# Gathered rows in six tiles instead of five, and a chunk's edge attributes in four transfers instead of one

### Which function is being tuned?

```python
h = relu(layernorm(x))                       # every node
xs, xv = split(h[dst])                       # 64 scalars, 32 vectors of 3, gathered per edge
es, ev = split(edge_attr)                    # 8 scalars, 8 vectors of 3, per edge
s1 = einsum('ea,eb,abc->ec',   xs, es, W1);  s2 = einsum('eai,ebi,abc->ec', xv, ev, W2)
v1 = einsum('ea,ebi,abc->eci', xs, ev, W3);  v2 = einsum('eai,eb,abc->eci', xv, es, W4)
messages = concat(s1 + s2, v1 + v2) @ Wm + bm     # scales left out
agg = segment_sum(messages, src, 50000)      # added up per node
out = x + h + concat(h, agg) @ Wu + bu
```

### Which lines change?

`NXG` becomes 6: POOL gathers six chunks ahead before the first scatter, and chunk k + 6 beside the scatters of chunk k. The load of the attributes becomes four loads, one per kind, each of 4,096 bytes on each partition, with a semaphore of its own. For a chunk k of 2 or more, kind 0 waits for 5 products of chunk k - 2, kind 1 for all 7, kind 2 for one product of chunk k - 1 as well and kind 3 for two. On DVE, `p_s` now waits for kind 0 alone, and each `p_v` for the further kind that it reads.

```diff
-NXG = 5
+NXG = 6
...
-        attr_in = [sem(f"attr_in{s}") for s in range(2)]
+        attr_in = [[sem(f"attr_in{s}_{kind}") for kind in range(4)] for s in range(2)]
...
-                if k >= 2:
-                    sp.wait_ge(product, STEPS * (k - 1))
-                sp.dma_start(attr[:, s].rearrange("p k j e -> p (k j e)"),
-                             attr_t[k].unsqueeze(0).broadcast_to([MUL1, 4, 8 * CHUNK])).then_inc(attr_in[s], 16)
+                for kind in range(4):
+                    if k >= 2:
+                        sp.wait_ge(product, STEPS * (k - 2) + (5, 7, 8, 9)[kind])
+                    sp.dma_start(attr[:, s, kind].rearrange("p j e -> p (j e)"),
+                                 attr_t[k, :, 2 * CHUNK * kind:2 * CHUNK * (kind + 1)].unsqueeze(0).broadcast_to([MUL1, 4, 2 * CHUNK])
+                                 ).then_inc(attr_in[s][kind], 16)
...
-                    dve.wait_ge(attr_in[s], 16 * (k // 2 + 1))
+                    dve.wait_ge(attr_in[s][0], 16 * (k // 2 + 1))
...
                     for i in range(3):
                         dve.wait_ge(v_fill, 3 * k + i + 1)
+                        dve.wait_ge(attr_in[s][1 + i], 16 * (k // 2 + 1))
```

### Where does the old version spend its time?

The page is one execution under the profiler, slowest core; times in us unless marked ns, Lnnn a source line. Parts: engine busy times, 40 slices in busy tenths (PEclk is TensorE's granted clock), DMA queues, the critical chain, the costliest instruction groups (busy, mean ns, idle before and its releaser), DMA issues.

```text
span 1124.9 us, 21116 instructions
## 1 busy us (share of the span) xinstructions
PE 1008.3 (90%) x7970; PEld 720.8 (64%) x7970; DVE 904.9 (80%) x1390; ACT 784.0 (70%) x1730; POOL 728.9 (65%) x741
## 2 busy tenths in 40 slices
PE   4999999999769999998988998899888889899981
PEld 4799999999736666555655556556545556555551
DVE  6567777777479999997988898888888897898960
ACT  4788888888547777676766676767665667677651
POOL 3567777777754765767655775746656657766654
PEclk9999999999969999998998999999999998999996
DMA  8799999998765766767665766566576566667722
GB/s 297 247 336 352 352 353 350 352 350 306 268 244 159 198 207 210 190 191 215 197 203 142 209 194 206 145 201 176 159 207 197 144 195 180 175 201 211 201 28 26
DMA packets 75185, 246.80 MB, mean 219 GB/s; under 512 B 11022, under 2 KB 40494, under 8 KB 68812
## 3 DMA queue, kind: packets, MB, share of 16 engines
q1 hardware_dynamic: 37356, 213.15, 51.2%
q0 software_dynamic: 37728, 32.30, 19.1%
HBM read 165.19 MB, written 80.22 MB: 218 GB/s over the span
## 4 chain that ended last, share of the span: by engine, by line
PE 34%; DMA 32%; POOL 22%; issue 9%; DVE 1%; ACT 1%; SPq 0%; POOLq 0%; DVEq 0%; ACTq 0%
DMA out<-msg,row_i 29%; PE psum L262 19%; POOL out L694 17%; PE psum L250 5%; POOL xg L688 5%; PE psum L346 3%; PE psum L297 2%; DMA xg<-h_rows,dst_all 2%; PE psum L383 1%; DMA attr<-attr_t 1%; PE psum L367 1%; DMA prod<-x 1%; DVE prod L668 1%; PE psum L373 1%; PE psum L330 1%
## 5 line engine op out<-in xcount | busy, mean ns | idle before, releaser
L694 POOL DMA_INDIRECT out<-msg,row_i x196 | 317.9, 1622 | 233.2 <-DMA out<-msg,row_i 169.7
L668 DVE TENSOR_TENSOR prod<-psum,attr 128x2048 f32<-128x2048 f32 x147 | 331.8, 2284 | 37.1 <-PE psum L297 32.2
L346 PE MATMUL psum<-prod,w_sb 128*32 128x512 f32 x1372 | 304.8, 595 | 0.4 <-DVE prod L677 0.4
L688 POOL DMA_INDIRECT xg<-h_rows,dst_all x196 | 208.0, 1061 | 61.2 <-issue 59.4
L262 PE MATMUL psum<-prod 128*128 128x160 f32 x1568 | 236.5, 305 | 2.0 <-DVE prod L590 2.0
L262 PEld LDWEIGHTS psum<-prod 128*128 128x128 f32 x1568 | 219.3, 193 | 6.5 <-DVE prod L590 2.4
L425 ACT ACTIVATE prod<-prod,nbias,rstd 128x160 f32<-128x160 f32 x392 | 171.6, 511 | 35.0 <-POOL nbias L715 35.0
L346 PEld LDWEIGHTS psum<-prod,w_sb 128*32 128x32 f32 x1372 | 79.9, 110 | 152.7 <-issue 139.7
L677 DVE TENSOR_TENSOR prod<-psum,attr 128x3072 f32<-128x3072 f32 x49 | 164.1, 3349 | 0.0
L660 DVE TENSOR_TENSOR prod<-psum,attr 128x2048 f32<-128x2048 f32 x49 | 111.9, 2284 | 53.8 <-issue 53.7
L617 DVE TENSOR_TENSOR prod<-psum,prod 128x320 f32<-128x320 f32 x196 | 86.2, 478 | 81.1 <-POOL prod L722 67.1
(11 more groups left out here) (75 smaller groups left out, 1545.5 us busy)
## 6 DMA issues: line engine op xcount, KB each, us to landing
attr<-attr_t SPq DMA_DIRECT2D x49, 2048.0 KB, 9.1
prod<-x SPq DMA_DIRECT2D x48, 640.0 KB, 6.1
h_rows<-prod SPq DMA_DIRECT2D x48, 640.0 KB, 4.4
out<-prod SPq DMA_DIRECT2D x48, 640.0 KB, 4.8
src_row<-src_rows SPq DMA_DIRECT2D x49, 256.0 KB
xg<-h_rows,dst_all POOLq DMA_INDIRECT x196, 4.4
out<-msg,row_i POOLq DMA_INDIRECT x196
prod<-wu_top_blocks SPq DMA_DIRECT2D x1, 640.0 KB, 6.6
```

Of the source, the lines that this page charges most:

```text
L346: mm = nc.tensor.matmul(bank[4][64 * h:64 * h + 32, :], w[:, 32 * h:32 * h + 32], p, start=(m == 0), stop=(m == 6))
L668: nc.vector.tensor_tensor(p_v[s][:, i], bank[far + i % 2].unsqueeze(1).unsqueeze(1).broadcast_to([P, 2, 2, CHUNK]), attr[:, s, 0:2 + i:1 + ...
L688: nc.gpsimd.indirect_dma_start(out=xg[:, k % NXG, t], out_offset=None, in_=h_rows, in_offset=bass.IndirectOffsetOnAxis(ap=dst_all[:, TPC * ...
L694: nc.gpsimd.indirect_dma_start(out=out, out_offset=bass.IndirectOffsetOnAxis(ap=row_i[:, k % NMSG, t:t + 1], axis=0), in_=msg[:, k % NMSG, ...
```

### How long did it take before?

| | |
|---|---|
| three runs | 1130.12, 1137.18, 1145.76 us |
| the profiled execution | 1126.74 us |
| its span, first to last instruction | 1124.9 us |
| PE busy | 1008.3 us (90%) |
| DVE busy | 904.9 us (80%) |
| ACT busy | 784.0 us (70%) |
| POOL busy | 728.9 us (65%) |
| hardware DMA queue (all loads and stores of SP) | 213.15 MB in 37,356 packets, 51.2% of 16 DMA engines |
| software DMA queue (all gathers and scatters of POOL) | 32.30 MB in 37,728 packets, 19.1% |

### What did the forecast say?

POOL's late-landing scatters, behind attribute loads, were taken to hold back the edge stage. From 1126.74 us, -71.4 for chunks 2 to 48 and -6 at the end gave 1049.3; +4.6 residue and +5 for slower runs gave 1059, range 1043 to 1116.

### What happened to the run time?

Run time went down by 5.8%.

| | before | after |
|---|---|---|
| median of four runs | 1135.56 us | 1073.28 us |
| runs | 1130.12 to 1145.76 | 1068.45 to 1094.12 |
| ratio, 95% interval | | 0.9424 [0.9352, 0.9497] |
| the profiled execution, its span | 1126.74, 1124.9 | 1094.12, 1092.3 |

The forecast was 1059 us with a range of 1043 to 1116. The kernel before took from 1094 to 1160 us over the chips on which it ran, so each ratio is taken against runs of it made beside the kernel in question.

A forecast was written before the change was run, and what follows sets the result against it.

The forecast's parts named there:

- the diagnosis: Edge stage: POOL's scatters land late behind 16 KB attribute rows, up to 5.0 us a pair; POOL waits 3.46 us a chunk.
- the second rival: Same bytes, same waits: scatter waiting stays 3.46 us a chunk and only the sixth tile counts; 1111 or 1116 us, chance 0.16.
- 4 KB packets at 0.16 to 0.175 us: Attribute loads: time per 4 KB packet, so eight on an engine make 1.3 to 1.4 us per kind; upper end 0.63.
- One for one, or in one piece: DMA queues: load and scatter rows alternate singly, 1.8 us waiting a chunk; or a kind's eight rows pass together, 1.1.
- Waits of 1.8 us a chunk: POOL's scatter waiting instead of 3.46, the middle of 0 to 3.6; POOL then needs 14.5 us a chunk against 14.27.
- the first rival: Between: scatter waits of 2.0 to 3.2 us a chunk, POOL still decides in part; 1075 to 1105 us, chance 0.12.
- Lateness up to 21.8 us is then free: POOL's lateness costs nothing up to 13.5 + 8.3 us, so waits up to 2.0 us a chunk are free.
- -6 us at the end: Last scatters began at 1110.74 though `row_i` was ready at 1103.62; POOL on time gains 7.1, counted as 6.
- The sixth tile: Gathered rows: allows one more chunk of POOL lateness, 14.27 us at most, counted as 8.3 us because of `msg`.
- The next limit is `msg`: After the sixth tile, the three `msg` tiles limit POOL's lateness, with 8.3 us left there.
- Edits at no cost: SP's three more DMAs a chunk, the later `src_row` load and three new DVE waits: taken as 0 us.
- the slower rival: Both pairs of every chunk wait 2.78 us, 5.56 a chunk, POOL at 18.3 us a chunk; 1207 us, chance 0.06.

The follow-up runs named there:

- the best version: Changed kernel with five tiles, its four loads also released by counts POOL writes after each scatter pair: 1047.94 us, 0.9352 of the kernel before.
- the halves of the partitions: Changed kernel with five tiles, attributes in two loads of 64 partitions each with 16 KB rows, at seven and nine products: 1173.0 us, 1.0458 of the kernel before.

### Why was the prediction right, and where it was not?

The median lies in the range and 14 us above the forecast, and the diagnosis was right. That it came so near owes something to luck. The sum gave 1049.3 us for the profiled execution, and that took 1094.1. The 5 us added for runs slower than the profiled one had the wrong sign here: the median lies 21 us below it. The range is wide because it takes in the second rival. The sum below takes apart the 45 us of the profiled execution; how the 14 us of the median are shared out no profile shows.

- **Diagnosis: right.** Attribute loads make the scatters late (wait 13.5 us without them), and without them the edge stage runs at 657.90 / 46 = 14.3 us a chunk.
- **4 KB packets at 0.16 to 0.175 us: right**, 0.17 here and 0.952 x 16 x 3 / 268 = 0.17 in the single load. (The upper bound was read low: 15 of the 142 packets of the earlier trace rows are under 512 bytes, and without them a 2 KB packet takes 0.388 x 16 x 2 / 127 = 0.098, so twice that is 0.196.) But the conclusion that a scatter waits less because a packet is shorter fell: one load of 4 KB rows waits 174.1 us. The gain comes from releasing the kinds at four times (1068.3 us against 1154.21).
- **One for one, or in one piece.** The prediction took the alternation of the earlier trace rows for the whole of a load. It holds for the later part alone: first a load passed by itself on each engine, with 17 packets of the single load of 4 KB rows, 5 of the 16 KB rows before the change, and 7 of a kind's 8 in the changed kernel. The Trainium skill, "DMA: Bandwidth & Descriptors", section "Queues, rings and completion order", gives typically 9 to 17 descriptors from one queue before the engine turns; the 17 agree, while the 5, and the alternation that follows, with 147 against 129, do not show it. That one kind would go nearly in one piece, the prediction's other reading, is what the pair shown does; the 1.1 us of waiting a chunk that went with it did not come.
- **Waits of 1.8 us a chunk: the term that was too small.** From POOL's first scatter of chunk 0 (349.20) to that of chunk 43 (1015.74) it waited 109.9 us, 109.9 / 43 = 2.6 us a chunk. POOL's chunk is then 12.74 + 2.6 = 15.3, near the 15.25 of the late window (its scatters came every 15.5). How much of the 2.6 is the load's lead, and how much is that a pair meets several kinds, was not taken apart. The chunks 2 to 48 took 1027.14 - 345.50 = 681.6 us instead of 656.4: **+25.2 us**. A wait of 2.6 is what the first rival had (2.0 to 3.2); its 1075 to 1105 holds the profiled execution, and the median lies between it and the forecast.
- **"Lateness up to 21.8 us is then free": the step that failed.** It is free for DVE, and for longer than worked out: DVE holds its 14.26 us up to chunk 22, and POOL's first scatter of that chunk comes 27.8 us after its row numbers. The sum 13.5 + 8.3 was wrong in itself, since the 8.3 us of the earlier trace rows were left where POOL was already 22.9 us late. But lateness is not free for POOL, which still has every late scatter to issue when the products are done. The sum had -6 us at the end for a POOL on time; it was 20.0 us late instead, and from chunk 48's start to the end of the span it took 65.16 us instead of 51.54, +13.6, where the forecast had -6: **+19.6 us**. 1049.3 + 25.2 + 19.6 = 1094.1, the profiled execution. Eight tiles and five of `msg` show the step by itself: DVE is as early as without loads, and the last scatters are 33.6 us late.
- **The sixth tile** was therefore worth nothing that these runs can tell: six tiles alone gained nothing, the change without it was no slower, and eight with five of `msg` stayed at 1080.
- **The next limit is `msg`: right, but it was not to be reached.** ACT's wait for it is 109.8 us, and `rep_x` keeps only its first 12.7. The prediction had set just this as a sign of being wrong, and the waits were beyond what it called free. The other two signs, long 4 KB packets and waits above 3 us a chunk, did not come (137.8 / 49 = 2.8).
- **Edits at no cost: right.** With four loads and their waits on DVE, 46 chunks take 657.10 us in the best version, 14.28 each.
- **Loads open nearly all the time, the slower rival: not here.** It had 5.56 us of waiting a chunk; the nearest to it are four loads at one time, with 201.2 us of wait in all, 4.1 a chunk, and the halves of the partitions, with 222.9 us, 4.5 a chunk. The fit of the Trainium skill that the prediction weighed beside it ("DMA: Bandwidth & Descriptors", section "Anatomy of one DMA") is given there for transfers that GpSimd issues, and these loads are SP's. By its estimates the whole load takes 6.8 us and one of the four 3.2; the profiles have 9.1 and 5.2 from issue to landing (medians).

### What carries over to other kernels?

Where a chain in order on one engine sets the end, a deeper ring only lends time: look at how late its last link starts, and price each us of its waits in full. A large load beside small transfers whose landing is waited for should be placed by those transfers: released right behind them, in pieces, rather than by when its buffer comes free; neither smaller rows nor more transfers by themselves did it here. A released piece has to be tried at its place, since wider spacing was worse and two larger pieces better.

### What did the runs show of the hardware?

- A load's packet took 0.098 us at 2 KB, 0.17 at 4 KB and 0.63 at 16 KB: roughly in proportion to its bytes. To 64 partitions instead of 128 the 16 KB packet took 1.17 us.
- A load went ahead of a scatter whose issue had ended: 17 packets of 4 KB on each engine, or 5 of 16 KB, some 3 us in both, and some 7 of a kind's 8 in the changed kernel. After that the two queues took turns.
- The mean granted clock was 0.96, stretches at 1.2 GHz among those at 2.4, where PE was idle 55 of 628 us, 0.98 where it was idle 19 of 396, and 1.00 where it was idle 1 of 657 (the loads released by the scatters). The clock was lower where PE stood idle more; that the one caused the other no run separates.
